# The outer taps of a scanned convolution on half and quarter tiles of the TensorE array

**Profile.** The page is one execution under the profiler, slowest core; times in us unless marked ns, Lnnn a source line. Parts: engine busy times, 40 slices in busy tenths (PEclk is TensorE's granted clock), DMA queues, the critical chain, the costliest instruction groups (busy, mean ns, idle before and its releaser), DMA issues. The chain is left out here.

```text
span 9774.7 us, 229561 instructions
## 1 busy us (share of the span) xinstructions
PE 8967.7 (92%) x78380; PEld 6538.1 (67%) x78380; DVE 7681.8 (79%) x13137; ACT 6204.3 (63%) x10311; POOL 2234.4 (23%) x900
## 2 busy tenths in 40 slices
PE   0499999999999999999959999999789998999999
PEld 0388888888888888888747777777545554555554
DVE  8788888888888888888758888888567777777777
ACT  0277777777777777777747777777556664333333
POOL 0144444444444444444300000000022221000000
PEclk9999999999999999999989999999899999999999
DMA  9522222222222222222274555555299996444444
GB/s 407 190 46 45 45 45 45 45 45 45 45 45 45 45 45 45 45 45 45 37 75 54 63 63 63 64 63 63 37 348 379 379 379 236 172 172 176 176 172 172
DMA packets 1906335, 1150.18 MB, mean 118 GB/s; under 512 B 1623764, under 2 KB 1764694, under 8 KB 1863254
## 3 DMA queue, kind: packets, MB, share of 16 engines
q1 hardware_dynamic: 1773142, 1015.04, 40.4%
q10 hardware_dynamic: 133120, 134.23, 4.2%
HBM read 746.41 MB, written 402.65 MB: 118 GB/s over the span
## 5 line engine op out<-in xcount | busy, mean ns | idle before, releaser
L695 POOL TENSOR_TENSOR attn_kb<-attn_kst,attn_mask 64x2048 f32<-64x2048 f32 x512 | 1841.0, 3596 | 2259.3 <-ACT attn_kst L848 2234.6
L754 PE MATMUL attn_scores<-attn_kb,attn_qb 128*128 128x256 f32 x8192 | 2042.8, 392 | 9.0 <-DVE attn_ss L930 0.8
L754 PEld LDWEIGHTS attn_scores<-attn_kb,attn_qb 128*128 128x128 f32 x8192 | 1473.3, 190 | 279.1 <-issue 19.0
L465 PE MATMUL scan_conv<-scan_u,scan_cw 128*128 128x512 f32 x3072 | 1405.5, 593 | 14.2 <-DVE scan_u L419 14.2
L930 DVE TENSOR_TENSOR attn_ss<-attn_scores,attn_mx 128x1024 f32<-128x1024 f32 x1024 | 1254.2, 1225 | 69.4 <-PE attn_turned L765 1.8
L927 DVE TENSOR_REDUCE attn_mx<-attn_scores 128x16 f32<-128x1024 f32 x1024 | 1243.7, 1215 | 8.3 <-PE attn_scores L754 8.3
L865 ACT ACTIVATE attn_ss<-attn_ss 128x1024 f32<-128x1024 f32 x1024 | 1086.5, 1061 | 151.4 <-DVE attn_ss L930 138.8
L765 PE MATMUL attn_turned<-attn_ident,attn_ss 128*128 128x128 f32 x8192 | 1061.9, 273 | 2.3 <-issue 2.3
L499 ACT ACTIVATE scan_g<-scan_conv,scan_cb 128x512 f32<-128x512 f32 x512 | 351.7, 687 | 965.9 <-PE scan_conv L465 965.9
L190 POOL COPY proj_src<-proj_raw 128x2048 f32<-128x2048 f32 x128 | 243.5, 1902 | 3087.7 <-DMA proj_raw<-in_x 2287.5
L765 PEld LDWEIGHTS attn_turned<-attn_ident,attn_ss 128*128 128x128 f32 x8192 | 926.4, 141 | 2.8 <-issue 2.6
(11 more groups left out here) (170 smaller groups left out, 16284.9 us busy)
## 6 DMA issues: line engine op xcount, KB each, us to landing
attn_xt<-in_x SPq DMA_DIRECT2D x256, 512.0 KB, 4.1
proj_raw<-cat SPq DMA_DIRECT2D x128, 1024.0 KB, 6.4
proj_raw<-in_x SPq DMA_DIRECT2D x128, 1024.0 KB, 8.5
y<-proj_ys ACTq DMA_DIRECT2D x128, 1024.0 KB, 6.7
scan_y<-y SPq DMA_DIRECT2D x64, 2048.0 KB, 7.7
out<-scan_out SPq DMA_DIRECT2D x256, 512.0 KB, 4.7
cat<-attn_lo SPq DMA_DIRECT2D x4096, 16.0 KB
mix_images<-in_x SPq DMA_DIRECT2D x16, 4096.0 KB, 45.2
```

The lines of the kernel that those rows point to most:

```text
L465: last = nc.tensor.matmul(pc[c][:], cw[:, d, :], u[c][:, :, d:d + H2], start=(d == 0), stop=(d == 2))
L695: last = nc.gpsimd.tensor_tensor(kb[k][s][r, 8 * half:8 * half + 8], kst[half][r].unsqueeze(2).to_broadcast([64, 8, HEADS, 64]), mask[r].u ...
L754: last = nc.tensor.matmul(ps[c % 2][:, w], qb[k][s][:, q], kb[k][s][:, q].rearrange("p h t -> p (h t)"), start=True, stop=True)
```

**Timings so far.**

| what | value |
|---|---|
| time, median of 3 | 9777.06 us |
| profiled execution, its own time | 9776.64 us |
| its span in the profile | 9774.7 us |
| mean granted TensorE clock | 0.988 |
| PE busy, share of the span | 8967.7 us, 92% |
| DVE busy | 7681.8 us, 79% |
| ACT busy | 6204.3 us, 63% |
| first and last start of the scan's convolution matmuls | 8214.7 and 9758.0 us |

**Task.**

```python
# 8 images, H = W = 256, C = 64, K = 5 taps along H
def conv_col(col):                       # col: [B, H, C]
    return conv_general_dilated(col, kernel, window_strides=(1,), padding=[(2, 2)],
                                dimension_numbers=('NWC', 'WIO', 'NWC'))
def step(h, xcol):
    g = relu(conv_col(xcol + h) + b)
    return (g, g)
xs = moveaxis(inputs, 2, 0)[::-1]        # inputs = group_norm(x)
_, gs = scan(step, zeros, xs)
out = x + moveaxis(gs[::-1], 0, 2)
```

**Change tried.** The middle tap is done as two matmuls of 2 images each (256 columns) with the full array, into two PSUM banks, one for each pair of images (o = 0 and 1). A second copy of the weights has its output rows (the two parities) exchanged and serves the second pair of images, whose result therefore stands on exchanged partitions. The non-zero parts of the outer taps are then done in two groups: four matmuls on half tiles (128 rows x 64 columns of the array, 256 data columns each), and four on quarter tiles (64 x 64, 256 data columns each). The relu of a half becomes three activations: one for the first pair of images, and two of 64 partitions for the second pair, which put the exchanged rows back.

```diff
--- before.py
+++ after.py
@@ -344,10 +344,11 @@
         o = [p.sbuf(f"o{i}", [P, B, H2]) for i in range(2)]
         outb = [p.sbuf(f"out{i}", [P, 2 * B, 8, C]) for i in range(2)]
         ident = p.sbuf("ident", [P, P])
-        cw = p.sbuf("cw", [P, 3, P])
+        cw = p.sbuf("cw", [P, 2, 3, P])
         cb = p.sbuf("cb", [P, 1])
         shift = p.sbuf("shift", [P, B])
-        pc = [p.psum(f"conv{i}", [P, BH, H2]) for i in range(2)]
+        pc = [[p.psum(f"conv{i}{o}", [P, 512]) for o in range(2)] for i in range(2)]
+        Q = BH // 2
         po = [[p.psum(f"turned{i}{c}", [P, BH, P]) for c in range(2)] for i in range(2)]
         const, cleared, shifted, passed_sp = (p.sem(k) for k in ("const", "cleared", "shifted", "passed_sp"))
 
@@ -461,8 +462,21 @@
             def _(pe):
                 def convolve(t, c):
                     pe.wait_ge(u_ready[c].sem, u_ready[c].done(t))
-                    for d in range(3):
-                        last = nc.tensor.matmul(pc[c][:], cw[:, d, :], u[c][:, :, d:d + H2], start=(d == 0), stop=(d == 2))
+                    images = lambda o, rows, d: u[c][rows, Q * o:Q * o + Q, d:d + H2]
+                    result = lambda o, cols: pc[c][o][cols, 0:Q * H2].rearrange("p (b h) -> p b h", b=Q)
+                    every = slice(0, P)
+                    half = (slice(0, 64), slice(64, P))
+                    for o in range(2):
+                        nc.tensor.matmul(result(o, every), cw[:, o, 1, :], images(o, every, 1), start=True, stop=False)
+                    for o in range(2):
+                        for r in range(2):
+                            cols = half[r ^ o]
+                            nc.tensor.matmul(result(o, cols), cw[:, o, 2 * r, cols], images(o, every, 2 * r), start=False, stop=False)
+                    for r in range(2):
+                        for o in range(2):
+                            cols = half[r ^ o]
+                            last = nc.tensor.matmul(result(o, cols), cw[half[r], o, 2 - 2 * r, cols], images(o, half[r], 2 - 2 * r),
+                                                    start=False, stop=True)
                     last.then_inc(conv[c].sem, 1)
 
                 def turn(t, k, c):
@@ -496,7 +510,12 @@
                     a.wait_ge(conv[c].sem, conv[c].done(t))
 
                     a.wait_ge(o_ready[c].sem, o_ready[c].done(t - 2))
-                    nc.scalar.activation(g[k % 2][:, half], pc[c][:], ACT.Relu, bias=cb[:, 0:1]).then_inc(relu[c].sem, 1)
+                    made = lambda o, rows: pc[c][o][rows, 0:Q * H2].rearrange("p (b h) -> p b h", b=Q)
+                    low, high = slice(0, 64), slice(64, P)
+                    first, second = slice(c * BH, c * BH + Q), slice(c * BH + Q, (c + 1) * BH)
+                    nc.scalar.activation(g[k % 2][:, first], made(0, slice(0, P)), ACT.Relu, bias=cb[:, 0:1])
+                    nc.scalar.activation(g[k % 2][low, second], made(1, high), ACT.Relu, bias=cb[high, 0:1])
+                    nc.scalar.activation(g[k % 2][high, second], made(1, low), ACT.Relu, bias=cb[low, 0:1]).then_inc(relu[c].sem, 1)
 
                 def fetch(i, k, c):
                     t = i * UN + k
@@ -1472,7 +1491,7 @@
                 tap = 2 * (d - 1) + pi - po + 2
                 if 0 <= tap < 5:
                     m[pi, :, d, po, :] = w[:, tap, 0, :]
-    return np.ascontiguousarray(m.reshape(P, 3, P))
+    return np.ascontiguousarray(np.stack([m, m[:, :, :, ::-1]], 2).reshape(P, 2, 3, P))
 
 
 def build(nc, out, x, params, dft, **a):
```

**Predicted.** TensorE was taken to bound the scan: per half step 0.43 us of array work saved against 0.54 us for three switches, 0.11 us more, x 512 = 56 us slower, so 9830 us, range 9690 to 9960.

**After the run.** Run time stayed within half a per cent, up by 0.31%.

The changed kernel takes 9807.97 us (median of 8 runs, 9804.52 to 9811.39) against 9777.27 us for the kernel before: ratio 1.0031, 95% interval 1.0020 to 1.0042, so 0.3% slower. In the profiled executions 23.9 us of the loss lie in the scan: from its first convolution matmul to its last transpose it takes 1569.7 us (8218.4 to 9788.1), where the kernel before takes 1545.8 (8214.7 to 9760.5). That is 0.047 us for each of the 512 half steps. Most of the rest is not array work. The scan starts 3.7 us later, 2.7 us of that in a longer wait of VectorE for the first columns (`scan_y`, 8.60 us after 5.91); a kernel with the same tiles, further down, starts at 8214.8, so this is not taken for an effect of the change. And the measured time exceeds the profiled span by 4.8 us, where it was 1.9; every run of the changed kernel and of those made from it has 3.9 to 4.9 us there, and why is open.

The account below looks back on a forecast made before the run.

Parts of the forecast that it names:

- What bounds the scan: In the scan, TensorE sets the pace: busy for all of 500 us at full clock, VectorE for 385 us.
- The array work saved: Per half step, convolution's array work falls from about 2.57 us to 2.15 us, 0.43 us less.
- The changes of shape: Per half step, three switches between full, half and quarter tiles at 0.17 to 0.19 us each add 0.54 us.
- The sign: Whole kernel: slower, chance 0.6, as 0.54 us of switches against 0.43 saved gives 0.11 us more per half step.
- short matmuls: Half-tile and quarter-tile matmuls in the scan: not overlapping fully, they account only for the range's upper end, 9960 us.
- The relus hidden: Three activations per half take 1.3 us, 0.6 more; a half's chain of 5.0 us stays below two half steps' 6.2.
- The way to the other side: Scan switches largely overlapped, some 0.07 us each: 0.22 us saved per half step, 9665 us; faster by over 0.2%: chance 0.3.

**Why the prediction was right.**

The prediction was 9830 us, some 56 us slower by 0.11 us in each of the scan's 512 half steps (one half of the images, one column). Measured were 30.7 us slower, 23.9 us of them in the scan, 0.047 us per half step. The main cause is as forecast: the tiles save 0.43 us of array work in each half step, and three changes of the array's shape cost 0.46 us. The number that shows it is that of the same matmuls in another order: a step of the scan (two half steps) has 6 changes of shape. With equal shapes brought together, 4 changes, the kernel took 9743.7 us, 76 us less than a control with 6 changes (9820.0 us), which has the transposes of both halves of the images behind the second half's convolution, as that kernel has. With full and half tile matmuls interleaved, 10 changes, it took 9988.0 us, 180 us more than the changed kernel.

**What bounds the scan: right.** TensorE was taken to set the pace. After the change it is still busy for all of a 500 us stretch at full clock (granted share 1.00), and it waits for no other engine there.

**The array work saved: right.** The prediction had 0.86 us for the middle tap, 0.86 for the half tiles if two run side by side, and 0.43 for the quarter tiles if four do. The full group measured 0.87 us with no change of shape beside it, and the half tile group 0.87 without the cost of a change (two such groups back to back take 1.88 us, one alone between changes 1.01), for four matmuls that would take 1.73 us one after the other (2.60 us for twelve records in the kernel with the taps on the full array). The quarter group has a change on both sides in every kernel here and was never seen without; its 0.59 us would be 0.43 + 0.16 if four run side by side at full rate, which is argued and not shown. One after the other its eight records would be 1.73 us by the same rate. With zero-padded half tiles in its place the kernel took 9950.1 us, 142 us more, so it does run wider than the half tiles, as 0.59 us against 0.87 says too. The Trainium skill's page "TensorEngine Tiling (Array Packing)", section "Key Properties", says that tiles load weights and multiply independently; the half group's 0.87 us agrees for f32 matmuls.

**The changes of shape: right in kind, this is the term that was mis-sized.** The step that put them at 0.17 to 0.19 us each, three for 0.54 us, was taken from the projection, the stage ahead of the scan, where a pair of half tile matmuls and eight transposes share 2.07 us that hold 1.72 us of work. In the scan the three add up to 0.46 us: 0.09 on the full group (0.96 against 0.87), 0.14 on the half tile group (1.01 against 0.87), 0.16 on the quarter group (0.59 against 0.43) and 0.07 on the transposes (0.50 against 0.43). The 0.16 rests on 0.43 us for the quarter tiles' work; the times of whole kernels don't. From whole kernel times one change costs 0.149 us (equal shapes brought together against that control, 76.3 us for 512 changes) to 0.176 us (ten changes per step against six, 180 us for 1024), so 0.45 to 0.53 us for three. Why the projection's is dearer wasn't tried.

The sign hung on this term: with 0.43 us saved and 0.016 us for the shorter matmuls, three changes at less than 0.14 us each would have made the scan faster (an estimate from these numbers). The forecast was right in sign, but by a small difference of two larger terms, and in the scan it was about twice too large (56 against 24 us). Of the 30.7 us measured, some 3 lie outside the profiled span, and the prediction had no term for them.

The Trainium skill's page "TensorEngine Tiling (Array Packing)", section "Key Properties", also says: "Changing tiling mode (not just tile) drains the TensorE". The trace fits: at each change the first weight load starts only with its matmul, after 0.33 to 0.39 us without a load and with no engine to wait for, while from transposes to full group, without a change, it runs ahead of the matmul by 0.11 us. The drain itself is not seen, as the ends of matmuls are modelled in the profile. It also fits that with the matmuls the same and the number of changes different, the time follows that number.

**What was left out: short matmuls.** The prediction gave them no cost inside its sum. Twice as many records of 256 columns cost 0.016 us per half step: with the outer taps back on the full array, but the split and the three relus kept, the kernel took 9795.7 us, 15 us over the 9780.4 of the kernel before beside it, and 8 of these 15 us lie in the scan's matmuls (1553.9 against 1545.8 us). So the account of a half step closes: 3.01 - 0.43 + 0.46 + 0.02 = 3.06 us.

**The relus hidden: right.** The chain of one half was put at 5.0 us with the three relus, 1.2 us below two half steps. The changed kernel's timeline, all engines:

```profile
8500.11 0.47 ACT L516 ACTIVATE scan_g<-scan_conv,scan_cb 128x256 f32<-128x256 f32 x1 [1.01 <-PE scan_conv L478]
...
8500.60 0.47 ACT L517 ACTIVATE scan_g<-scan_conv,scan_cb 64x256 f32<-64x256 f32 x1
...
8501.08 0.47 ACT L518 ACTIVATE scan_g<-scan_conv,scan_cb 64x256 f32<-64x256 f32 x1
...
8501.65 0.69 DVE L420 TENSOR_TENSOR scan_u<-scan_z,scan_g 128x512 f32<-128x512 f32 x1 [0.74 <-ACT scan_g L518]
```

The relus take 1.44 us (8500.11 to 8501.55), estimated at 1.3, and `u` is done at 8502.34, 1.19 us before the convolution that reads it starts at 8503.53, where 1.2 was forecast. The activations of 64 partitions take 471 and 467 ns, the one of 128 partitions 474, for 256 columns: half the partitions save nothing.

**The way to the other side.** The prediction's other way was that the changes of shape are largely overlapped, at some 0.07 us each: then 9665 us. Each cost twice that. What gets under the kernel before is having fewer of them: with the equal shapes next to each other it took 9743.7 us, 0.37% faster than before (ratio 0.9963, 0.9949 to 0.9977).

**What to carry to other kernels.**

For f32 matmuls like these, array tiles pay only if they save more array time than about 0.15 us for each change of tile shape, so count the changes per loop turn first; then order the work so that groups of one shape meet, across independent halves too. A group on smaller tiles is worth its own shape only if it saves more than that change: here the quarter tiles do, by 0.28 us against the same work on half tiles with zero weights. When a stream of matmuls bounds the stage and the recurrence has slack, splitting the relu costs the stage nothing; but read the slack from the timeline before moving work around it: with the transposes moved, it fell from 1.19 to 0.41 us for one half of the images. Where a list of waits names an engine, see on the timeline when that engine was done, before taking it for the cause.

**What the runs showed of the hardware.**

- f32 matmuls run side by side on half tiles at full rate: eight records of 256 columns in 0.87 us, where eight on the full array take 1.73 (8601.26 to 8602.99 with the taps on the full array).
- A change of tile shape costs 0.15 to 0.18 us on average over the changes seen (between full, half and quarter tiles), at the full granted clock. Part of it lands on the group before, part on the group behind: a pair of full matmuls takes 0.43 us alone, 0.53 with a change behind it and 0.63 with one on both sides; four half tile matmuls take 0.87 us, 0.91 with a change in front and 0.97 with one behind.
- A full matmul record of 256 columns costs 0.216 us in a stream, and half of one of 512 columns 0.215 (the scan's convolutions, 2.594 and 2.578 us per half step).
- An activation of 256 columns takes 467 to 471 ns on 64 partitions and 474 ns on 128.
